# Five products of zeros ahead of TensorE's first wait for weights, in an audio tower on eight cores

## Chip, cores and metric

One Trainium2 chip, all eight cores, each with its own share of the sequences and no exchange between them. Times are device microseconds of the slowest core; a run's time is as good as its latest core. A difference of about 0.5% is what a measurement of this kernel can tell from none.

## What is computed

64 sequences of 256 frames by 128 features pass through three stages: a sliding convolution of 8 taps to 64 channels, a linear recurrent attention over the 248 positions that are left, and a mixture of 8 experts with the best two chosen for each position.

```python
def reference(x, ...):
    h = _L0_tok_ref(x, filt, W_k, b_k)          # windows of 8 frames: einsum('blfd,fd,fdk->blk'), + b_k, relu
    h = h + _L0_attn_ref(_layernorm(h), ...)    # r, w, k, v, a, g projections; scan of a 64 x 64 state
    h = h + _L0_ffn_ref(_layernorm(h), ...)     # router, top 2 of 8 experts, 64 -> 128 -> 64, gelu
    return h
```

## The kernel before

Each core has eight sequences, in two quads (q = 0 and 1) of four. A quad has its own tiles and its own four banks of PSUM. Every engine runs a list that is written out by hand; between engines only semaphores hold the order. So TensorE (`pe`, the block from line 381) does its calls strictly in the order in which they stand from line 781 on, the block's last part.

The start is what matters here. SyncE issues five loads at once (lines 291 to 295): `first` (weights and filter of the convolution, 268 KB), the even frames of quad 0's x, its odd frames (256 KB each), all of quad 1's x (512 KB) and `front` (the other weights). VectorE scales the convolution's weights by the filter (L1432), forms differences of them (`w_step` at L1434, `w_diff` at L1436), and adds even and odd frames of x for quad 0 (`sum_x(0)`, L1240).

The convolution uses a split into even and odd frames with three parts (`conv`, line 416 on, its products at L430): part 2 has 5 taps and reads the even frames alone; part 0 has 4 taps and reads the sum of even and odd frames; part 1 has 4 taps and reads the odd frames and `w_diff`. A tap is two calls, one for each half of PSUM's partitions, and each float32 call appears in the trace as two MATMULs. So on quad 0 part 2 is 20 MATMULs, parts 0 and 1 are 16 each, 52 in all, and in the trace they stand as three groups: 16 that read `w_step`, 20 that read `first` (the last 4 of part 2, then part 0) and 16 that read `w_diff`. Behind them come parts of quad 1's convolution, whose first group reads `w_step` again. The two halves of a tap run side by side in the array, so MATMULs start closer together than one lasts.

The first lines of TensorE's list, and what they wait for:

```python
pe.wait_ge(zeroed, 1)          # GpSimd's memsets of minus_half, zeros, table_seat (L351 to L353)
pe.wait_ge(first_loaded, 16)   # the load of `first`
conv(0, 2, range(0, 3))        # waits w_built, edge_built (w_step, by VectorE and ScalarE), x_even
conv(0, 2, range(3, 5))
conv(0, 0, range(0, 2))        # waits x_summed: VectorE's sum of even and odd frames
conv(0, 0, range(2, 4))
conv(0, 1, range(0, 2))        # waits w_built 3 (w_diff), x_loaded
```

`keep_warm(q, k, columns)` (L400) multiplies the tile `zeros` by itself into columns 256 on of bank k of quad q; nothing reads the result. It stands at three later places of the list already, each with `FILL` = 256 columns, which is one call and two MATMULs. Quad 1's convolution is the first to write its banks with values that are read.

When parts 0 and 1 are done, ScalarE and VectorE form the convolution's output `hT` (L986, L1256, L991), and `centre_h(0)` (L439) starts the first layer norm. The rest of the program hangs on that chain. The load of `rest` is issued after `x1_ready` and that of `w_up` after `kt_ready`, both products of the same chain.

Of the kernel before, what the change touches and what calls it, by code (L numbers as in the profile page):

```python
# [25 lines left out]
BANKS = 4  # L26
# [8 lines left out]
FILL = 256  # L35
# [94 lines left out]
def audio_tower(nc, x, weights, out):  # L130
    SA = NCH * D

    with ExitStack() as ctx:
# [13 lines left out]
        def bank(q, k):  # L147
            return psum[:, BANKS * q + k, :]
# [233 lines left out]
        def _(pe):  # L382
# [13 lines left out]
            def keep_warm(q, k, columns):  # L396

                for at in range(0, columns, 2 * P):
                    n = min(2 * P, columns - at)
                    mm(bank(q, k)[:, 2 * P:2 * P + n], zeros[:, 0:P], zeros[:, 0:n], start=True, stop=True)  # L400
# [15 lines left out]
            def conv(q, part, taps):  # L416

                t = Q[q]
                if 0 in taps:
                    pe.wait_ge(w_built, (1, 3, 2)[part])  # L420
                    if part == 2:
                        pe.wait_ge(edge_built, 1)
                    pe.wait_ge(*((S[q]["x_summed"], nth(q, "x_summed")) if part == 0 else (x_even, 16) if q == 0 and part == 2 else (x_loaded[q], 16)))
                w = (wconv[:, ::2, :], w_diff, w_step)[part]
                count = (4, 4, 5)[part]
                at = (0, 0, T)[part]
                for f in taps:
                    for a in range(2):
                        data = (t.x_sum[:, 2 * a:2 * a + 2, :], t.xT[:, 2 * a:2 * a + 2, 1, :], t.xT[:, 2 * a:2 * a + 2, 0, :])[part]
                        last = mm(bank(q, 2 + (part > 0))[dup[a], at:at + T].rearrange("p (b n) -> p b n", b=2), wconv[:, 7, :] if part == 2 and f == 4 else w[:, f, :],  # L430
                                  data[:, :, f:f + T // 2], start=(f == 0), stop=(f == count - 1), skip_group_check=True)
                if part != 2 and count - 1 in taps:
                    last.then_inc(S[q]["conv_done"], 1)
# [345 lines left out]
                    last.then_inc(S[q]["gathered"], 1)  # L779

            pe.wait_ge(zeroed, 1)
            pe.wait_ge(first_loaded, 16)
            conv(0, 2, range(0, 3))
            conv(0, 2, range(3, 5))
# [784 lines left out]
```

## Time and profile before

| | |
|---|---|
| median of 3 runs | 138.5 us (138.24 to 138.96) |
| span of the profiled execution, slowest core (core 0) | 137.0 us |
| spans of the eight cores | 134.3 to 137.0 us |
| the profiled execution's own time | not given apart from its span; the median lies 1.5 us above the span |
| TensorE busy, core 0 | 118.1 us, 86% of the span |
| VectorE, ScalarE, GpSimd busy | 73.6, 67.1, 39.1 us |
| share of TensorE in the chain that ended last | 74% |

The span runs from a core's first instruction to its last. Start times in a timeline are microseconds from the start of that core's span. The granted clock is given as a share of full speed, 2.4 GHz. In the first microseconds it reads 1.00 on every core, whatever the pace at which MATMULs start there, so for the start the pace has to be read as well.

### The profile page before, as it was taken

Reading aid. Unit: us, or ns where it says so; the run is one execution under the profiler, and the core shown is the slowest. Engines: PE = TensorE matmul, PEld = TensorE weight load, DVE = VectorE, ACT = ScalarE, POOL = GpSimd, SP = SyncE. Lnnn points to the kernel's source line nnn. Section 1 sums busy time; section 2 is a strip of 40 time slices with the busy share of each in tenths; the row PEclk is TensorE's granted clock in tenths of the full one; section 3 lists DMA queues with packets and bytes.
Section 4 is the critical chain, followed back from the end, with each engine's and each line's share of the span. In section 5 each row is a group of like instructions: output and inputs, shape, how many; then the busy total and the mean of one; then the engine's idle time right before and its main releaser. Section 6 shows DMA issues by size and latency. Waiting matters only on the chain.

```text
span 137.0 us, 6089 instructions; the slowest of 8 cores (134.3 to 137.0 us)
## 1 busy us (share of the span) xinstructions
PE 118.1 (86%) x2774; PEld 80.8 (59%) x2774; DVE 73.6 (54%) x155; ACT 67.1 (49%) x128; POOL 39.1 (29%) x68
## 2 busy tenths in 40 slices
PE   0099998999998999899898797869899999999980
PEld 0066675353365558688787576743656357795660
DVE  0350124969989887852423565575854853461450
ACT  4100254698965585345434351368357766435600
POOL 8103040525453410000000404003078000798330
PEclk9999999999999999999999999999999999999999
DMA  3770000500022000000000000000000000000004
GB/s 106 177 269 7 0 5 0 170 5 0 0 65 100 2 7 5 0 5 5 5 5 5 5 5 0 5 5 0 5 0 5 0 0 7 5 5 0 5 5 153
DMA packets 2090, 3.94 MB, mean 29 GB/s; under 512 B 144, under 2 KB 1168, under 8 KB 2064
## 3 DMA queue, kind: packets, MB, share of 16 engines
q1 hardware_dynamic: 2064, 3.55, 8.3%
q8 instruction: 22, 0.36, 1.1%
q14 instruction: 4, 0.03, 0.1%
HBM read 3.02 MB, written 0.52 MB: 26 GB/s over the span
## 4 chain that ended last, share of the span: by engine, by line
PE 74%; DVE 9%; ACT 7%; DMA 4%; issue 2%; POOL 1%; SPq 0%; DVEq 0%; ACTq 0%
PE psum L748 11%; PE psum L430 10%; PE psum L735 10%; PE psum L387 8%; PE psum L595 4%; DMA late<-in_x 4%; PE psum L611 3%; PE psum L462 3%; PE psum L558 2%; PE psum L439 2%; PE psum L776 2%; PE psum L762 1%; PE psum L671 1%; PE psum L472 1%; PE psum L658 1%
## 5 line engine op out<-in xcount | busy, mean ns | idle before, releaser
L332 POOL TENSOR_TENSOR st<-st,minus_half 128x8 f32<-128x8 f32 x6 | 10.3, 1712 | 54.6 <-DVE st L1245 54.6
L349 POOL TENSOR_TENSOR kT<-kT,early 128x512 f32<-128x512 f32 x12 | 15.1, 1275 | 18.2 <-DVE early L1425 17.9
L1101 ACT ACTIVATE early<-psum,rest 128x512 f32<-128x512 f32 x24 | 15.3, 690 | 3.8 <-PE psum L735 3.8
L735 PE MATMUL psum<-staged_hats,w_up 64*64 64x512 f32 x128 | 16.8, 605 | 0.1
L1425 DVE TENSOR_TENSOR early<-psum,conv_sum_gate 128x512 f32<-128x512 f32 x14 | 9.7, 690 | 10.9 <-PE psum L748 9.6
L748 PEld LDWEIGHTS psum<-rest,early 128*64 128x64 f32 x384 | 12.1, 138 | 5.7 <-issue 4.0
L748 PE MATMUL psum<-rest,early 128*64 128x64 f32 x384 | 13.3, 224 | 0.2 <-DVE kT L1425 0.2
L430 PE MATMUL psum<-late,w_step 128*64 128x248 f32 x32 | 5.6, 498 | 6.6 <-DMA late<-in_x 6.6
L1339 DVE TENSOR_TENSOR gate_rows<-psum,rest 128x512 f32<-128x512 f32 x10 | 6.9, 690 | 3.6 <-PE psum L595 3.6
L1076 ACT COPY aT_XT<-psum 128x512 f32<-128x512 f32 x8 | 4.7, 587 | 6.8 <-PE psum L387 6.8
L430 PEld LDWEIGHTS psum<-late,w_step 128*64 128x64 f32 x32 | 3.1, 179 | 7.9 <-issue 6.6
L1070 ACT COPY gate_rows<-psum 128x512 f32<-128x512 f32 x8 | 4.7, 588 | 4.8 <-PE psum L611 4.8
L1251 DVE TENSOR_TENSOR cent<-psum,st 128x512 f32<-128x512 f32 x6 | 4.1, 690 | 5.4 <-POOL st L332 5.4
L1245 DVE TENSOR_REDUCE st<-sq_y 128x8 f32<-128x520 f32 x6 | 4.2, 692 | 5.3 <-ACT sq_y L982 5.3
L611 PE MATMUL psum<-gate_rows,aT_XT 64*64 64x64 f32 x256 | 5.4, 221 | 1.7 <-ACT aT_XT L1076 1.4
L611 PEld LDWEIGHTS psum<-gate_rows,aT_XT 64*64 64x64 f32 x256 | 4.6, 134 | 3.0 <-ACT aT_XT L1076 2.5
L982 ACT ACTIVATE sq_y<-psum 128x512 f32<-128x512 f32 x6 | 3.6, 605 | 5.3 <-PE psum L439 4.9
L1348 DVE COPY sa<-psum 128x128 f32<-128x128 f32 x8 | 2.3, 290 | 7.0 <-PE psum L658 7.0
L595 PE MATMUL psum<-gate_rows,NA 64*64 64x64 f32 x256 | 5.6, 223 | 0.5 <-ACT gate_rows L1070 0.5
L595 PEld LDWEIGHTS psum<-gate_rows,NA 64*64 64x64 f32 x256 | 4.5, 134 | 2.5 <-ACT gate_rows L1070 2.5
L336 POOL TENSOR_TENSOR st<-st,minus_half 128x8 f32<-128x8 f32 x2 | 4.5, 2270 | 5.1 <-DVE st L1270 5.1
L430 PE MATMUL psum<-late,first 128*64 128x248 f32 x40 | 6.0, 435 | 0.0
(210 smaller groups left out, 271.0 us busy)
## 6 DMA issues: line engine op xcount, KB each, us to landing
front<-in_front SPq DMA_DIRECT2D x1, 577.5 KB, 8.0
rest<-in_rest SPq DMA_DIRECT2D x1, 568.0 KB, 3.4
late<-in_x SPq DMA_DIRECT2D x2, 256.0 KB, 5.8
late<-in_x SPq DMA_DIRECT2D x1, 512.0 KB, 7.0
w_up<-in_up SPq DMA_DIRECT2D x1, 512.0 KB, 3.5
out<-sq_y SPq DMA_DIRECT2D x2, 256.0 KB, 3.0
first<-in_first SPq DMA_DIRECT2D x1, 268.0 KB, 3.6
```

What stands on the lines that cost most here:

```text
L332: nc.gpsimd.tensor_tensor(Q[q].st[:, 1, :], Q[q].st[:, 0, :], minus_half[:], ALU.pow).then_inc(S[q]["norm_rstd"], 1)
L349: nc.gpsimd.tensor_tensor(t.acc[:], t.acc[:], t.product[:, e % 2, :], ALU.add).then_inc(S[q]["added"], 1)
L387: last = nc.tensor.transpose(bank(q, k)[:, c * P:(c + 1) * P], src[:, c * P:(c + 1) * P], eye[:])
L430: last = mm(bank(q, 2 + (part > 0))[dup[a], at:at + T].rearrange("p (b n) -> p b n", b=2), wconv[:, 7, :] if part == 2 and f == 4 else w[: ...
L595: last = mm(bank(q, b)[dup[a], c * HALF:(c + 1) * HALF], t.NA[dup[b], a, c, 0, :], inverse[dup[b], c, a, :], start=True, stop=True)
L611: last = mm(bank(q, 2 + a)[dup[b], c * HALF:(c + 1) * HALF], t.XT[dup[a], c, b, :], t.Y[dup[a], c, b, :], start=True, stop=True)
L735: last = mm(bank(q, k)[dup[b], :], w_up[dup[a], e, b * HALF:(b + 1) * HALF], Q[q].xnT[dup[a], :], start=True, stop=True)
L748: last = mm(bank(q, DOWN_BANK)[dup[b], c * P + a * D:c * P + a * D + D], Q[q].hid[e % HID_SLOTS][a][:, chunk_b(c, b)], w_down[:, e, :], st ...
L1070: copy(swapped(Q[q].X), quarters(q, 2)).then_inc(S[q]["z_ready"], 1)
L1101: activation(Q[q].hid[e % HID_SLOTS][a], bank(q, UP_BANKS[n % len(UP_BANKS)]), ACT.Gelu, bias=b_up[:, e:e + 1]).then_inc(S[q]["act_done"], 1)
L1339: tt(swapped(Q[q].Y), quarters(q, 0), spread8(masks[:, 3 + lvl, :]), ALU.mult).then_inc(S[q]["y_ready"], 1)
L1425: tt(grp(to), grp(bank(q, DOWN_BANK)), wide(t.gate[:, :, e]), ALU.mult).then_inc(S[q]["gated"], 1)
```

## The change

Five calls of `keep_warm` with 256 columns each are put between TensorE's two first waits, into banks 0, 1, 2, 3 and 0 of quad 1. They need the tile of zeros alone. TensorE's list is otherwise the same, and so are those of the other engines and all loads.

```diff
             pe.wait_ge(zeroed, 1)
+            for k in range(5):
+                keep_warm(1, k % BANKS, FILL)
             pe.wait_ge(first_loaded, 16)
             conv(0, 2, range(0, 3))
             conv(0, 2, range(3, 5))
```

## Rows read from the trace of the kernel before

**Rows 1.** Cores view: microseconds from the first to the last instruction, mean granted clock
```profile
core 0: 137.0 us, clock 1.000
...
core 2: 135.8 us, clock 1.000
...
core 4: 135.2 us, clock 1.000
core 5: 135.7 us, clock 0.998
...
core 7: 136.5 us, clock 0.994
```

**Rows 2.** Timeline of TensorE on core 0: start us, us, line, count, idle before
```profile
6.62 3.58 PE L430 MATMUL psum<-late,w_step 128*64 128x248 f32 x16 [6.62 <-DMA late<-in_x]
9.95 3.33 PE L430 MATMUL psum<-late,first 128*64 128x248 f32 x20
13.10 1.86 PE L430 MATMUL psum<-late,w_diff 128*64 128x248 f32 x16
14.78 1.44 PE L430 MATMUL psum<-late,w_step 128*64 128x248 f32 x12
```

**Rows 3.** Timeline of TensorE on core 5
```profile
5.27 3.58 PE L430 MATMUL psum<-late,w_step 128*64 128x248 f32 x16 [5.27 <-DMA late<-in_x]
8.60 0.69 PE L430 MATMUL psum<-late,first 128*64 128x248 f32 x4
10.33 1.90 PE L430 MATMUL psum<-late,first 128*64 128x248 f32 x16 [1.03 <-DVE late L1240]
...
13.70 1.46 PE L430 MATMUL psum<-late,w_step 128*64 128x248 f32 x12
...
21.02 0.60 PE L400 MATMUL psum<-zeros 128*128 128x256 f32 x2
```

**Rows 4.** Timeline of VectorE on core 5: sum of the x halves
```profile
9.49 0.69 DVE L1240 TENSOR_TENSOR late<-late 128x512 f32<-128x512 f32 x1 [4.53 <-DMA late<-in_x]
```

**Rows 5.** Timelines of TensorE on core 2 and on core 7
```profile
5.45 3.57 PE L430 MATMUL psum<-late,w_step 128*64 128x248 f32 x16 [5.45 <-DMA late<-in_x]
...
13.60 1.44 PE L430 MATMUL psum<-late,w_step 128*64 128x248 f32 x12
...
6.81 3.58 PE L430 MATMUL psum<-late,w_step 128*64 128x248 f32 x16 [6.81 <-DMA late<-in_x]
...
14.86 1.43 PE L430 MATMUL psum<-late,w_step 128*64 128x248 f32 x12
```

**Rows 6.** One line on core 5: durations in ns min/median/max, first and last start
```profile
L400 PE MATMUL psum<-zeros x6: 379/380/483, 21.0 to 27.6; 128*128 128x256 f32 x6
```

**Rows 7.** Timeline of GpSimd on core 0: zeros and the signal behind them
```profile
0.77 0.31 POOL L352 MEMSET zeros<- 128x256 f32 x1
1.02 0.10 POOL L353 MEMSET table_seat<- 128x2 f32 x1
```

**Rows 8.** Timeline of VectorE on core 0: sum of the x halves
```profile
8.30 0.69 DVE L1240 TENSOR_TENSOR late<-late 128x512 f32<-128x512 f32 x1 [2.90 <-DMA late<-in_x]
```

**Rows 9.** Timelines of VectorE on core 2 and on core 7: sum of the x halves
```profile
7.19 0.69 DVE L1240 TENSOR_TENSOR late<-late 128x512 f32<-128x512 f32 x1 [2.16 <-DMA late<-in_x]
...
7.57 0.69 DVE L1240 TENSOR_TENSOR late<-late 128x512 f32<-128x512 f32 x1 [2.90 <-DMA late<-in_x]
```

**Rows 10.** Stretches of core 7's end: us, busy of each engine, clock, DMA share, GB/s
```profile
core 7: us, PE busy (x) PEld busy (x) DVE busy (x) ACT busy (x) POOL busy (x), PEclk, DMA share, GB/s
...
132.00:133.00 1.00, 0.79 (x56) 0.65 (x46) 0.74 (x3) 0.00 (x0) 0.00 (x0) 1.00 0.00 0
...
134.00:135.00 1.00, 0.00 (x0) 0.00 (x0) 0.00 (x0) 0.00 (x0) 0.00 (x0) 0.97 0.27 96
135.00:136.00 1.00, 0.00 (x0) 0.00 (x0) 0.00 (x0) 0.00 (x0) 0.00 (x0) 0.50 0.61 229
```

**Rows 11.** Stretches of core 0's end, the same columns
```profile
133.00:134.00 1.00, 0.02 (x3) 0.00 (x0) 0.69 (x1) 0.00 (x0) 0.00 (x0) 1.00 0.34 121
...
135.00:136.00 1.00, 0.00 (x0) 0.00 (x0) 0.00 (x0) 0.00 (x0) 0.00 (x0) 1.00 0.60 227
```

## The prediction

> **What bounds the kernel now.** I read the cores first: the time is that of the slowest of eight, and their spans differ by 2.7 us [rows 1]. By the chain of waits TensorE holds 74% of core 0's (the table above), and ahead of its first product there stands only the landing of x. So I went to TensorE's timeline of the start, core by core.
>
> On core 0 the first 16 MATMULs of 248 columns start within 9.95 - 6.62 = 3.33 us, 208 ns apart; the 16 that read `w_diff` take 14.78 - 13.10 = 1.68 us, 105 ns apart [rows 2]. Same shape, half the pace: 1.2 GHz and then 2.4 GHz, though the clock column reads full. Of the 20 MATMULs between them, which take 3.15 us, n were slow: 208n + 105(20 - n) = 3150 gives n = 10. So 26 MATMULs ran slow, for 5.4 us, until about 12.05, and cost 26 x 103 ns = 2.7 us. Before its first MATMUL TensorE had done nothing for 6.6 us.
>
> Core 5 shows what limits this. Its first 16 MATMULs are as slow, the next 4 begin at 8.60, and then TensorE waits 1.03 us for VectorE's sum of the x halves, until 10.33; the 32 after that take 13.70 - 10.33 = 3.37 us, all at full pace [rows 3]. The sum began at 9.49 because the odd frames landed then, and took 0.69 [rows 4]. On this core the slow pace costs nothing: the load decides.
>
> The end of quad 0's convolution (the next group's start) sets a core's span: 14.78 and 137.0 on core 0, 13.70 and 135.7 on core 5, 13.60 and 135.8 on core 2, 14.86 and 136.5 on core 7 [rows 1, 2, 3, 5]. The difference is 122.2, 122.0, 122.2 and 121.6 us. I take it as fixed for each core: behind this point the lists, the waits and the late loads hang on the chain and move with it.
>
> **The change, part by part.** *The added products.* Five calls are ten MATMULs of 128 rows, 128 columns of weights and 256 moving columns. Two such take 0.60 us in the trace, of which one lasts 0.38 us, so they start 0.22 us apart at full pace and 0.44 at half [rows 3, 6]. The zeros' signal is given at 1.02 + 0.10 us [rows 7], so they run from about 1.2; all at half pace they last 4.4 us, to 5.6. TensorE is idle then until 6.62 on core 0 and 5.27 on core 5, so they cost nothing on the first, and at most 0.3 us of start on the second, where 2.8 us of wait stand behind it. No other engine or queue is touched, and no one waits for the results.
>
> *The clock's head start.* The price of what I can't see, how long zeros must run before the clock rises, I bound by real products: core 0 needed 5.4 us of them. Core 5 needed 3.5: its first 16 are slow, and of the last 4 (8.60 to 9.3, 0.69 by the row) about half are. From 1.2 us this gives a rise between 4.7 and 6.6 us. At either end core 0 starts its first real product at full pace or within a product or two of it. The lower bound of the gain is nothing, if zeros don't count; the upper one is the whole 2.7 us. I take the upper, since nothing in the trace tells apart what TensorE multiplies, and then ask what is late next.
>
> *What is late next.* Part 2 of the convolution (20 MATMULs, 20 x 105 ns = 2.10 us) needs even frames alone; parts 0 and 1 (32, 3.36 us) need VectorE's sum, which is done 0.69 us after its start, and a signal of 0.06. The new end is the later of the two, plus 3.36:
> - core 0: 6.62 + 2.10 = 8.72, against 8.30 + 0.75 = 9.05 [rows 2, 8]; end 12.41 for 14.78, so 2.4 us less, span 134.6.
> - core 7: 6.81 + 2.10 = 8.91, against 8.32 [rows 5, 9]; end 12.27 for 14.86, 2.6 less, span 133.9.
> - core 2: 5.6 + 2.10 = 7.7, against 7.94 [rows 5, 9]; end 11.30 for 13.60, 2.3 less, span 133.5.
> - core 5: 7.7, against 9.49 + 0.75 = 10.24 [rows 3, 4]; end 13.7 as before, span 135.7.
> - the others stood at 135.2 or less [rows 1].
>
> The slowest core is then core 5, at 135.7 for 137.0: **1.3 us less**. So half of core 0's gain is lost to the core that waits for its odd frames. The sum is made against the profiled execution's span; the median of the runs is 138.5, 1.5 above it, and I carry that over: 137.2. In another execution another core's frames are late, by more or less; and the opened waits below take back a little in some. I forecast 137.3 us.
>
> Here a rule of the Trainium skill speaks against the change. The rows give 2.7 us, 2% of the span, for the slow start of core 0, and 0.9% for what the slowest core gets of it. The Trainium skill, page "TensorE: Matmul & The Clock Gate", Part 1, says of the ramp that its penalty is under 1% of a typical kernel's span and varies from run to run. By that figure a core would gain under 1.4 us and a kernel of this length would hardly show it; core 0's rows disagree, and the slowest core's sum agrees.
>
> **The rivals.**
> 1. *Zeros don't raise the clock, or not in time.* The calls that keep TensorE busy with zeros stand later in the list, where the clock is up already, so no row shows zeros raising it. If they don't, the first 26 MATMULs are slow again and the time is 138.5, as their own run is hidden. Against: the clock rose in the trace with ordinary MATMULs of the same kind.
> 2. *The clock falls again in the wait that the change opens* (the slower side). On core 5 part 2 would now end near 7.6 and the sum comes at 10.24: 2.7 us in which TensorE is idle, where it was 1.03. At the program's end core 7 did its last product at 132.8, and its clock column is 0.97 in the slice 134 to 135 and 0.50 after: it fell at 134.94, 2.1 us after the last product [rows 10]. Core 0 did its last at 133.02 and its clock is still full at 136 [rows 11]. So a pause of 2.7 us can lose the clock, and need not. If it does, the parts behind it run slow for as long as the stretches seen, 3.5 to 5.4 us, and lose half of that, 1.7 to 2.7 us: core 5 ends at 137.4 to 138.4, the time is 138.9 to 139.9, slower than before. It decides where the odd frames come over 2 us after part 2 is done, on the core that is last anyway. For: this is the core that sets the time. Against: it takes a pause placed badly, and the core with the late frames is one of eight. The Trainium skill, the same page, section "HAM oscillation — how this bites in real kernels", says that waits for transfers between bursts of products bring the slow clock back at each burst; by it this case would be the rule. The trace agrees at the program's end, and shows no fall in the 1.03 us pause of core 5.
> 3. *No core's frames are late.* Without a core like core 5 the time is core 0's or core 2's, 134.6 or so, and 136.1 us in all.
> 4. *The clock rises late on cores where the zeros end early*, so that a part of the gain is missing: 0.5 to 1 us less gain, 137.8 to 138.2.
>
> **How the numbers follow.** A difference of 0.5% (0.7 us) is about what a measurement can tell from none; faster is below 137.8, slower above 139.2. The forecast (the gain arrives, late frames bound it) has 0.54, of it 0.48 below 137.8 and 0.06 above. Rival 3 has 0.10, faster. Rival 1 has 0.12 and rival 4 has 0.08, both same, but for 0.02 of rival 4. Rival 2 has 0.16; since a median mixes executions in which it strikes with others, half of it is slower by over 0.5% and half within. That gives faster 0.60, same 0.32, slower 0.08; I put 0.02 more on slower for a fall on several cores: 0.60, 0.30, 0.10. The range reaches from near rival 3 to the edge of rival 2: 136.4 to 138.9.
>
> **What would show it.** In the profile after: ten MATMULs on L400 from about 1.2 us at 0.44 us pace, faster at the end; the first `w_step` group at 105 ns instead of 208 on every core, so some 2.0 us long with its last MATMUL's tail; TensorE's wait for L1240 up to nearly 3 us on the core with late odd frames; the `w_diff` group ending near 12.4 on core 0's likes and 13.7 on core 5's; spans closer together, the slowest near 135.7. I am wrong if the first `w_step` group is still 208 ns apart (rival 1), if the groups behind the wait for L1240 are slow (rival 2), or if the time behind the convolution's end is no longer 121.6 to 122.2 us.

## The result, and the profile after

The changed kernel takes 137.73 us (median of 14 runs, 137.1 to 138.53), the kernel before 138.47 us in the runs beside it. The ratio is 0.9951, with a 95% interval of 0.9928 to 0.9974: faster by 0.5%, or 0.7 us. Forecast were 137.3 us, in a range of 136.4 to 138.9. On the chip of the first four experiments (e1 to e4) pairs of cores ran almost whole executions at a mean clock of about 0.83, in 7 of 17 of the kernel before, 3 of 13 of e1 and all 21 of e2, e3 and e4, so of those four kernels only e1 has a time that can be read, and the other three were run again on another chip.

The profiled execution took 137.29 us. Its cores, from the cores view (us, mean granted clock):

```profile
core 0: 134.5 us, clock 1.000
core 1: 135.2 us, clock 1.000
core 2: 133.9 us, clock 1.000
core 3: 133.0 us, clock 0.998
core 4: 135.2 us, clock 0.996
core 5: 133.8 us, clock 0.997
core 6: 134.4 us, clock 0.988
core 7: 135.5 us, clock 0.994
```

Beside [rows 1] the cores with the longest spans came down: 137.0 to 135.5 for the slowest. But the slowest is now core 7, and not core 1 or 4, the two with the latest odd frames.

The start of core 4, which had the longest wait for its odd frames (timelines of TensorE and of VectorE; start us, us, line, count, idle before):

```profile
1.18 3.99 PE L400 MATMUL psum<-zeros 128*128 128x256 f32 x10 [1.18 <-POOL table_seat L353]
5.27 1.90 PE L430 MATMUL psum<-late,w_step 128*64 128x248 f32 x16
6.97 0.61 PE L430 MATMUL psum<-late,first 128*64 128x248 f32 x4
9.76 1.90 PE L430 MATMUL psum<-late,first 128*64 128x248 f32 x16 [2.17 <-DVE late L1242]
...
13.13 1.45 PE L430 MATMUL psum<-late,w_step 128*64 128x248 f32 x12
...
8.92 0.69 DVE L1242 TENSOR_TENSOR late<-late 128x512 f32<-128x512 f32 x1 [3.95 <-DMA late<-in_x]
```

The same on core 1, whose clock rose late:

```profile
1.18 4.63 PE L400 MATMUL psum<-zeros 128*128 128x256 f32 x10 [1.18 <-POOL table_seat L353]
5.97 2.52 PE L430 MATMUL psum<-late,w_step 128*64 128x248 f32 x16 [0.17 <-DMA late<-in_x]
8.32 0.60 PE L430 MATMUL psum<-late,first 128*64 128x248 f32 x4
9.72 1.90 PE L430 MATMUL psum<-late,first 128*64 128x248 f32 x16 [0.80 <-DVE late L1242]
...
13.09 1.45 PE L430 MATMUL psum<-late,w_step 128*64 128x248 f32 x12
```

Read them against [rows 2, 3]. Core 4's first `w_step` group lasts 1.90 us where core 0 and core 5 had 3.58 and the eight cores 3.3 to 3.6: it runs at full pace, 2.4 GHz, from its first MATMUL, and the zeros' own row is 3.99 us where it is 4.63 on core 1, since core 4's clock rose before they ended. On core 1 the group takes 2.52 us: 6 or 7 of its 16 MATMULs are still at 1.2 GHz, by 208n + 105(16 - n) = 2350 ns. Neither difference reaches the end. Both cores then stand and wait for VectorE's sum, 2.17 and 0.80 us, and the 32 MATMULs behind it take 3.37 us at full pace, as before. The sum could not start before 8.92 and 8.88, when the odd frames were there.

### The profile page after: what moved, and what is told of

Its sections match the earlier page's. It is cut to its first block, busy times and chain, and to the rows that moved or that the text cites. A ratio compares the mean times of both kernels' runs of the same rounds, so it can differ in the third digit from the quotient of the medians.

```text
span 135.5 us, 6109 instructions; the slowest of 8 cores (133.0 to 135.5 us)
## 1 busy us (share of the span) xinstructions
PE 121.8 (90%) x2784; PEld 83.7 (62%) x2784; DVE 73.6 (54%) x155; ACT 67.1 (50%) x128; POOL 39.1 (29%) x68
## 4 chain that ended last, share of the span: by engine, by line
PE 72%; DVE 9%; ACT 7%; DMA 4%; issue 3%; POOL 1%; SPq 1%; DVEq 0%; ACTq 0%
PE psum L748 11%; PE psum L735 10%; PE psum L387 8%; PE psum L430 7%; PE psum L595 5%; DMA late<-in_x 4%; PE psum L611 3%; PE psum L462 3%; PE psum L558 2%; PE psum L439 2%; PE psum L776 2%; PE psum L762 2%; PE psum L671 1%; PE psum L472 1%; PE psum L658 1%
## 5 line engine op out<-in xcount | busy, mean ns | idle before, releaser
L400 PE MATMUL psum<-zeros 128*128 128x256 f32 x16 | 6.6, 562 | 1.2 <-POOL table_seat L353 1.2
L400 PEld LDWEIGHTS psum<-zeros 128*128 128x128 f32 x16 | 4.1, 278 | 3.5 <-issue 1.6
L1082 ACT COPY r_sb<-psum 128x128 f32<-128x128 f32 x8 | 2.1, 267 | 7.8 <-PE psum L643 7.7
```

## The experiments

Ratios are against the kernel before in runs on the same chip. "End of the convolution" is the start of the second `w_step` group, as in the prediction. Theories and rivals with a letter are those of the expectations.

### Two calls

```diff
-            for k in range(5):
+            for k in range(2):
                 keep_warm(1, k % BANKS, FILL)
```

> Two calls of zeros instead of five: at half pace they run from 1.2 to about 3.1 us. Theory A (the gain is the clock's head start, and zeros must run until near the first real product for it): the first w_step group is slow on most cores again, 208 ns apart or partly so, and the time is at most 0.2% below the kernel before. Rival B (any early product helps, for instance by loading code or waking TensorE): the ratio stays at the 0.995 that five calls gave. Rival C (the five calls' gain is chance): ratio 1.000 here and no change of pace in any group.

Measured: 1.0032 (1.0009 to 1.0055), so not faster, and if anything slower. Core 7's timeline of TensorE:

```profile
1.18 2.07 PE L400 MATMUL psum<-zeros 128*128 128x256 f32 x4 [1.18 <-POOL table_seat L353]
6.45 3.57 PE L430 MATMUL psum<-late,w_step 128*64 128x248 f32 x16 [3.20 <-DMA late<-in_x]
...
14.52 1.43 PE L430 MATMUL psum<-late,w_step 128*64 128x248 f32 x12
```

After 2.07 us of zeros and 3.20 us of idling the real products run at 208 ns again, and from the first of them to the end it is 8.07 us, as in [rows 5] (8.05). On the eight cores the first group takes 3.38 to 3.58 us. Theory A holds and B falls: early products as such bring nothing. The run changes two things at once, how long the zeros last and how long TensorE idles behind them, so it doesn't show which of the two matters. The small loss is unexplained. Rival C, chance, falls with the second measurement of five calls below.

### The changed kernel on another chip, six calls, eight calls

The changed kernel unedited, and the count of calls set to 6 and to 8.

> The changed kernel once more, unedited, on the chip of these runs, as the yardstick for the three others. In runs with eight calls, and with five calls and held loads, the granted clock of pairs of cores went to about 0.83 on average for the whole program and the time to 149 to 150 us. Theory F (a property of the kernel: less pause in the dense convolution on both cores of a pair brings it): five calls alone stay near 137.7 us in most executions, ratio 0.993 to 0.998. Rival G (a property of that chip or hour): this one shows 149 us too, in as many executions as the kernels beside it.

> Six calls instead of five: zeros end near 6.2 instead of 5.7 us on cores with a late rise. Part 2 of the convolution starts up to 0.5 us later and the pause before the sum gets shorter by as much. Theory A and a full clock: ratio 0.993 to 1.000. Theory F: between five calls (no execution at 149 us in fourteen) and eight (all of seven), so some executions at 149 us. Rival G: as many as in the unedited one beside it.

> Eight calls. In the profile with five the clock rose between 4.4 and 7.3 us (worked out from where the pace doubles), and the zeros ended at 5.7, so some cores began real products slowly. Eight calls end near 6.5 to 7.0 at mixed pace. Theory A (load of the odd frames decides behind this point): part 2 of the convolution starts near 6.7 at full pace and ends near 8.8, still ahead of most cores' sum of the x halves at 8.8 to 9.8; the ratio to before is 0.992 to 0.998, as with five calls. Rival B (the late rise costs): the ratio falls to 0.990. Rival D (the zeros now delay real work): above 1.000.

> Eight calls, the same kernel as e2. Rival G: no 149 us; by theory A then the ratio is 0.992 to 1.000, like five and six calls (0.992 and 0.996 on one chip), with a first real product delayed to 6.5 to 7.9 us. Theory F: 149 us in most executions again.

Measured: five calls 0.9920 (0.9890 to 0.9949), six 0.9960 (0.9929 to 0.9991), eight 0.9963 (0.9936 to 0.9990). The profiled execution of the unedited kernel took 569.7 us and isn't used. Eight calls took 150.3 us on the chip with the low clock (e2), and 137.5 us here (e11), so theory F falls in the form that the kernel alone brings that clock on any chip. Whether these kernels make it likelier on the chip that showed it stays open: 21 of 21 against 7 of 17 speaks for it, but the runs were not made at the same moments.

More calls than five gain nothing that these intervals can tell. Core 5 with eight (timeline of TensorE):

```profile
1.18 6.20 PE L400 MATMUL psum<-zeros 128*128 128x256 f32 x16 [1.18 <-POOL table_seat L353]
7.30 1.90 PE L430 MATMUL psum<-late,w_step 128*64 128x248 f32 x16
...
12.80 1.43 PE L430 MATMUL psum<-late,w_step 128*64 128x248 f32 x12
```

All first groups take 1.90 us now, on all eight cores, but this core starts at 7.30 because the zeros end then, though its odd frames were summed from 7.17 on. The late rise of the clock is gone, and the products are delayed instead. Rival D, a loss against the kernel before, did not come.

### Filling the wait for the sum

```diff
             conv(0, 2, range(3, 5))
+            for k in range(3):
+                keep_warm(1, k % BANKS, FILL)
             conv(0, 0, range(0, 2))
```

> Five calls at the start, and three more between part 2 of the convolution and the first product that needs VectorE's sum, where TensorE pauses 0.3 to 2.2 us in the profile after. At full pace they take 1.3 us. Rival 2 of the prediction (the pause can lose the clock, and filling it holds it): on the clock nothing is gained, as no core lost it in the profile after; the time rises by what the calls overhang the pause on cores with a short one, up to 1 us. Theory F (no pause in the dense stretch brings the reduced clock): pairs of cores at 0.83 and about 149 us in most executions, as with eight calls.

Measured: 0.9961 (0.9929 to 0.9994), beside 0.9920 for five calls alone. The intervals overlap, so no benefit shows; the clock was not lost in the wait in the first place (core 4 above). On core 1 the timeline shows the price:

```profile
8.95 1.56 PE L400 MATMUL psum<-zeros 128*128 128x256 f32 x6
10.44 1.90 PE L430 MATMUL psum<-late,first 128*64 128x248 f32 x16
```

VectorE's sum had started at 7.43 and was done by 8.12, so the 1.5 us of zeros are pure delay there: the convolution ends at 13.84 and this is the slowest core, 136.4 us.

### Holding the later loads: the four corners

If the odd frames bound the gain, getting them sooner should be worth something with zeros and nothing without. Two ways, each with and without the five calls: hold the load of `front` alone, or that of quad 1's x as well, until quad 0's odd frames are there. In the diff the first added line is that of e3, e4, e10 and e12, the second that of e6 and e7; no kernel has both.

```diff
             sp.dma_start(Q[0].xT[:, :, 1, :], x[0][:, :, 1, :]).then_inc(x_loaded[0], 16)
+            sp.wait_ge(x_loaded[0], 16)
             sp.dma_start(Q[1].xT, x[1]).then_inc(x_loaded[1], 16)
+            sp.wait_ge(x_loaded[0], 16)
             sp.dma_start(front[:], weights["front"]).then_inc(front_loaded, 16)
```

Without zeros, `front` held, and both held (twice):

> The kernel before with the load of front held until quad 0's odd frames are there; the partner of e7, which measured 0.990 with five calls, where five calls alone had 0.992 beside it. Theory A (before the change the slow products hide the wait for the odd frames on the cores that set the time): the hold is worth nothing alone, 0.997 to 1.003. Rival H (the hold helps by itself, whatever the clock): 0.995 to 0.998.

> No zeros; SyncE waits for quad 0's odd frames before it issues quad 1's x and the load of front, so the odd frames share the transfer engines with fewer others. Theory A (before the change the slow pace of part 2 hides the wait for the odd frames): the sum of the x halves comes 1 to 2 us earlier on every core, and the time hardly moves, since the slowest cores were those with the slow clock: ratio 0.995 to 1.005. Rival E (the late loads now bind): quad 1's x lands at 12 us or later, TensorE waits there, ratio above 1.005.

> The kernel before with both later loads held, the same as e3, partner of e10. Theory A: without zeros the early odd frames bring little, 0.995 to 1.005. Theory F: 149 us in most executions again. Rival G: none of that.

With five calls, the same:

> Five calls of zeros, and SyncE holds the load of front alone until quad 0's odd frames are there; quad 1's x goes out at once as before. Theory A (the odd frames bound the gain): they share with less, but quad 1's x still competes, so they come 0 to 1 us earlier; 0.990 to 0.997 of the kernel before while the clock is full. Theory F: if the sum is ready when part 2 ends on most cores, the reduced clock shows in part of the executions.

> Five calls of zeros and the same hold of the two later loads. Theory A: with the odd frames early, the wait for their sum behind part 2 goes and the head start comes through on every core: quad 0's convolution ends near 11.5 instead of 11.5 to 13.1, and if quad 1's x is there by then the ratio to before is 0.985 to 0.990. If instead quad 1's x is late (it lands near 12), TensorE waits for that and the ratio is about that of five calls alone, 0.993 to 0.998. Rival B (the load is not what takes the gain): ratio 0.995 with unchanged group times.

> Five calls and both later loads held, the same kernel as e4, on whatever chip comes. Rival G (the 149 us of e4 was a state of that chip): near 136 us and a full clock but for short stretches at 0.81; theory A then wants 0.982 to 0.990 of the kernel before, as the odd frames are early on every core. Theory F (the kernel brings the reduced clock itself): 149 us again in every execution, with the kernel before beside it at 138.

e3 and e4 fell on the chip with the low clock (149.5 and 149.3 us). The others ran on one and the same chip, as did e8. The last two columns are means over the undisturbed executions of the slowest core's span and of all cores' spans:

| | ratio (interval) | slowest core, us | all cores, us |
|---|---|---|---|
| before | 1 | 136.3 | 135.3 |
| `front` held (e6) | 0.9995 (0.9973 to 1.0018) | 136.2 | 135.1 |
| both held (e12) | 0.9989 (0.9970 to 1.0009) | 136.0 | 135.0 |
| five calls (e8) | 0.9920 (0.9890 to 0.9949) | 135.3 | 134.2 |
| five calls, `front` held (e7) | 0.9902 (0.9867 to 0.9937) | 135.0 | 134.0 |
| five calls, both held (e10) | 0.9907 (0.9875 to 0.9939) | 135.1 | 133.7 |

Without zeros the holds are worth nothing that can be told from none, as theory A wanted. Rival H (0.995 to 0.998) gets no support, though the interval of e6 reaches down to 0.9973; rival E (above 1.005) falls. With zeros both are clearly faster than before, but not clearly faster than five calls alone: the intervals overlap. Theory A had asked for 0.982 to 0.990 in e10; 0.9907 misses that by a little, with an interval that reaches into it. The timelines say why. In e10 the frames are early. Core 4's TensorE and VectorE:

```profile
5.74 2.14 PE L431 MATMUL psum<-late,w_step 128*64 128x248 f32 x16
7.71 2.26 PE L431 MATMUL psum<-late,first 128*64 128x248 f32 x20
9.81 1.84 PE L431 MATMUL psum<-late,w_diff 128*64 128x248 f32 x16
11.48 1.42 PE L431 MATMUL psum<-late,w_step 128*64 128x248 f32 x12
...
6.57 0.69 DVE L1243 TENSOR_TENSOR late<-late 128x512 f32<-128x512 f32 x1 [1.54 <-DMA late<-in_x]
```

No wait for the sum is left on this core, and the convolution ends at 11.48 where core 4 of the changed kernel had 13.13. Over the eight cores this end lies between 10.95 and 12.00, against 11.46 to 13.13. So the bound by the odd frames is real and its latest end was moved by over 1 us. The hold has a price, which rival E had named: cores 3 and 7 now wait 0.43 and 0.59 us for quad 1's x at this end. They are not the ones that set the time (133.2 and 133.4 us). Yet core 4 is the slowest of the execution, at 135.6 us. The stretches view of core 4 (us, busy of each engine, clock, DMA share, GB/s) and the cores:

```profile
14.00:20.00 6.00, 6.00 (x85) 4.28 (x79) 2.03 (x3) 2.18 (x8) 1.65 (x1) 0.81 0.01 3
20.00:28.00 8.00, 7.52 (x91) 3.04 (x93) 4.67 (x8) 5.94 (x12) 2.06 (x1) 0.81 0.22 73
28.00:32.00 4.00, 3.89 (x75) 2.00 (x69) 3.61 (x6) 2.92 (x7) 2.49 (x1) 0.99 0.02 4
```

```profile
core 2: 133.0 us, clock 1.000
core 3: 133.2 us, clock 1.000
core 4: 135.6 us, clock 0.979
core 5: 134.9 us, clock 0.979
```

For some 15 us cores 4 and 5 are granted 0.81 of full speed. They stand 1.7 to 2.6 us above cores 2 and 3, which had none of it: behind the end of the convolution cores 4 and 5 have 124.1 and 123.2 us, cores 2 and 3 121.0 and 121.5. In e10 a pair with a mean clock of 0.979 was there in four of six executions, and held the slowest core in each of the four: 134.9 to 135.6 us. In the two without it the slowest was 134.5 and 134.7. So what more was gained at the start of the program is given back here; with six executions this is a reading of the traces, and no run took the low clock away to test it.

## Why the prediction was right, and where it was off

*The zeros' run.* Ten MATMULs from 1.18 us, 4.63 us with the last one's tail on most cores, ended at 5.8; forecast were 1.2, 4.4 and 5.6. They were not free on every core: on six of the eight the first real product starts right behind them, 5.74 us on core 3, which had begun at 5.17 before. That reaches the end on core 3 alone, the only one that waits neither for its even frames nor for the sum, and it is the fastest (133.0 us).

*The clock's head start.* Right: the first real group is at full pace or partly so on every core (1.90 to 2.52 us for 3.3 to 3.6), and the zeros do raise the clock, so rival 1 falls. In the two-call run the head start is missing, and the gain with it. On core 1 the rise came near 7.3 us (5.97 + 6.5 x 0.208); the forecast bound was 6.6. That is rival 4, and it was mostly hidden behind the wait for the sum.

*The pause keeps the clock.* Rival 2, the slower side, did not come. Core 4 paused 2.17 us and ran on at full pace, and filling the pause did not help. The rival was priced for a pause of 2.7 us, and none that long arose in this profile, so that such a pause keeps the clock is not shown: at the program's end the clock fell 2.1 us after the last product on core 6 and 5.3 us after it on core 0.

*What is late next.* Right in kind: the cores that end the convolution last in the profile after, 4 and 1, are the two with the latest odd frames, and their ends at 13.13 and 13.09 compare with 13.70 on core 5 before, which I had taken as the new last one.

*The fixed remainder behind the convolution.* This is the step that failed. I took it as 121.6 to 122.2 us and said that I'd be wrong if it were no longer that. It was not that narrow before the change either. I had read it from four cores; core 4 of the kernel before ends its convolution at 12.45, and its span of 135.2 [rows 1] leaves 122.7:

```profile
12.45 1.43 PE L430 MATMUL psum<-late,w_step 128*64 128x248 f32 x12
```

After the change seven cores have 121.2 to 122.2. Core 7, the slowest, has 135.5 - 11.94 = 123.6, where it had 121.6 before: it ends the convolution second earliest of all and the program last. The stretches view of core 7:

```profile
13.80:18.40 4.60, 4.60 (x77) 3.16 (x74) 0.93 (x2) 2.18 (x8) 1.65 (x1) 0.81 0.02 4
18.50:22.00 3.50, 2.90 (x52) 1.92 (x52) 1.35 (x3) 1.42 (x5) 0.00 (x0) 1.00 0.00 0
```

For 4.6 us it was granted 0.81, while TensorE was busy without a pause. The same stretch of the list, from the end of quad 0's convolution to the transposes (L387) behind quad 1's, on core 7 and then on core 5, which kept a full clock there:

```profile
11.94 1.45 PE L430 MATMUL psum<-late,w_step 128*64 128x248 f32 x12
...
19.48 0.66 PE L387 MATMUL psum<-front,cent 128*128 128x128 f32 x4
```

```profile
12.02 1.43 PE L430 MATMUL psum<-late,w_step 128*64 128x248 f32 x12
...
18.82 0.66 PE L387 MATMUL psum<-front,cent 128*128 128x128 f32 x4
```

7.54 us against 6.80: the low clock costs 0.74 us. A second part arises in the recurrence, at a full clock. VectorE's timelines on core 7 and then on core 5:

```profile
56.60 0.73 DVE L1336 COPY_PREDICATED X<-rest,psum 128x512 f32<-128x512 int32 x1 [0.53 <-PE psum L568]
...
68.63 0.29 DVE L1350 COPY sa<-psum 128x128 f32<-128x128 f32 x1 [2.13 <-PE psum L658]
```

```profile
56.26 0.73 DVE L1336 COPY_PREDICATED X<-rest,psum 128x512 f32<-128x512 int32 x1 [0.76 <-PE psum L568]
...
67.23 0.29 DVE L1350 COPY sa<-psum 128x128 f32<-128x128 f32 x1 [1.74 <-PE psum L658]
```

It is 12.03 us against 10.97 for the same products. Core 1 loses 0.8 us there against core 5, and so does core 4 of the kernel before, so this loss comes without the change too; its cause is open. Without its excess of 2.0 us core 7 would have ended at 133.5 and the slowest would have been 135.2, on cores 1 and 4. That the slowest span, 135.5, lies so near the forecast 135.7 is in part luck: it is another core, late for another reason.

*The size.* Forecast were 1.2 us of gain on the median, measured 0.7 in the first runs and 1.1 in those of e8 (138.11 to 137.0). Two terms were mis-sized. The gap between the slowest span and the time is 1.7 to 1.9 us in every execution of the changed kernel, not 1.5; so the profiled execution of before, at 137.0, was itself a slowish one, near 138.8, and its 1.3 us were measured from too high; 135.7 + 1.8 is 137.5, a gain of 1.0 (an estimate). And what core 7 lost behind the convolution was put at nothing. In the runs of e8 the means are 136.3 to 135.3 us for the slowest core and 135.3 to 134.2 for all cores, so there the slowest core kept about all of what the cores gained on average.

Of the Trainium skill, page "TensorE: Matmul & The Clock Gate", Part 1, I had used the statement that the ramp's penalty is under 1% of a typical span. The kernel's time agrees with it, 0.5 and 0.8%; core 0 does not, with 2.7 us of 137.0 in [rows 2].

## What to carry to other kernels

Where TensorE idles at the start until the first loads are in, products of zeros there can give it the fast clock for its first real products. In these runs 2.07 us of them followed by 3.2 us of idling gave nothing, 4.6 us up to those products gave most of it (first groups of 1.90 to 2.52 us), and 6.2 us gave all of it but delayed real work. Before counting the halved time of the slow products as gain, ask what they had been waiting behind: here core 0 lost 2.7 us to the slow clock and the time fell by 0.7 to 1.1, in part because a load was due anyway. And on several cores predict the slowest of the new spans, from more than one execution, not the new span of the one that was slowest.

## What the runs showed that I had not expected

The granted clock has a third level beside 1.2 and 2.4 GHz, 0.81 of full speed. In the runs of 136 to 138 us it comes on two neighbouring cores together, soon after quad 0's convolution, and lasts 4.1 to 15.2 us, in kernels with and without the zeros. Executions in which some pair had a mean clock near 0.979, the long kind, were 1 of 14 with five calls in the first runs, 4 of 12 with six, 6 of 12 with eight, 3 of 7 in e7, 4 of 6 in e10 and 3 of 12 in e12 (no zeros), and none in e5, e6, e8 and the 24 and 27 undisturbed ones of before beside them; there only smaller losses of clock (means of 0.985 to 0.997) were common. What decides where it comes was not settled. The Trainium skill, same page and part, tells of a peak-current limit that takes a whole die to 13/16 of the clock when a third core on it runs dense products, and holds it while the load lasts. The level fits the 0.81. The rest fits some executions only: in the profile of e7 all four cores of a die had it, for 15.2 us (mean clocks 0.976 to 0.979), and in three executions with six or eight calls all four show such means; but in e10 cores 4 and 5 had it and cores 6 and 7 of the same die did not (132.7 and 133.4 us, clock 1.000). In both it ended, at 28 us in e10, with the load going on. The measurement decides here.
